# Per-head attention: head pairs and their sums in each strip of the value product, normalised before the output projection

**Profiler page.** The page is one execution under the profiler, slowest core; times in us unless marked ns, Lnnn a source line. Parts: engine busy times, 40 slices in busy tenths (PEclk is TensorE's granted clock), DMA queues, the critical chain, the costliest instruction groups (busy, mean ns, idle before and its releaser), DMA issues. The chain is left out here.

```text
span 1102.3 us, 23053 instructions
## 1 busy us (share of the span) xinstructions
PE 926.5 (84%) x7776; PEld 703.2 (64%) x7777; DVE 557.2 (51%) x1351; ACT 388.9 (35%) x1030; POOL 229.7 (21%) x348
## 2 busy tenths in 40 slices
PE   4888839999997619999993999999668999998477
PEld 2444417777775619999992777777436777777255
DVE  3999944545454504334433455455235665663322
ACT  1444413444443301221220343333224666564511
POOL 2666620000001440000003111111023222320100
PEclk9999958999998559999996999999968999998555
DMA  4893030000000021111114000000000000000001
GB/s 162 311 374 112 19 102 9 13 8 11 7 4 1 11 81 35 38 34 33 38 62 120 11 12 15 10 10 1 8 11 8 9 8 10 7 0 1 0 29 48
DMA packets 40025, 49.10 MB, mean 45 GB/s; under 512 B 6884, under 2 KB 34812, under 8 KB 39976
## 3 DMA queue, kind: packets, MB, share of 16 engines
q1 hardware_dynamic: 36472, 39.46, 11.0%
q0 software_dynamic: 2640, 7.21, 2.0%
q10 hardware_dynamic: 864, 1.77, 0.4%
HBM read 36.07 MB, written 12.34 MB: 44 GB/s over the span
## 5 line engine op out<-in xcount | busy, mean ns | idle before, releaser
L766 DVE TENSOR_REDUCE a_smax<-a_p_s 128x4 f32<-128x512 f32 x128 | 82.0, 683 | 64.8 <-PE a_p_s L889 64.8
L774 DVE TENSOR_SCALAR a_q_t<-a_p_q,constants,a_q_bias 128x128 f32<-128x128 f32 x128 | 43.8, 405 | 100.3 <-PE a_p_q L831 100.3
L706 ACT ACTIVATE a_prob<-a_p_s 128x512 f32<-128x512 f32 x128 | 66.1, 603 | 69.0 <-PE a_p_s L938 69.0
L1267 PEld LDWEIGHTS e_p_h<-e_xs_t,e_w_now 128*128 128x128 f32 x736 | 88.1, 196 | 2.0 <-issue 0.9
L1267 PE MATMUL e_p_h<-e_xs_t,e_w_now 128*128 128x128 f32 x736 | 88.3, 280 | 0.5 <-ACT e_xs_t L1184 0.5
L1253 PE MATMUL e_p_y<-w,e_hidden_t 128*128 x368 | 83.2, 379 | 0.0
L1253 PEld LDWEIGHTS e_p_y<-w,e_hidden_t 128*128 128x128 f32 x368 | 68.2, 190 | 8.5
L1189 ACT ACTIVATE e_hidden_t<-e_p_h,e_b_now 128x128 f32<-128x128 f32 x92 | 26.2, 368 | 112.3 <-PE e_p_h L1267 112.3
L1360 POOL TENSOR_TENSOR p_norm<-p_norm,constants 128x12 f32<-128x12 f32 x16 | 37.1, 2321 | 137.0 <-DVE p_norm L1505 137.0
L170 POOL TENSOR_SCALAR a_rstd<-a_mv 128x1 f32<-128x1 f32 x32 | 6.1, 190 | 281.6 <-DVE a_mv L789 281.6
L1205 DVE TENSOR_SCALAR e_hidden_t<-e_p_h,e_b_now 128x128 f32<-128x128 f32 x92 | 25.9, 344 | 74.1 <-PE e_p_h L1267 74.1
(11 more groups left out here) (278 smaller groups left out, 2090.2 us busy)
## 6 DMA issues: line engine op xcount, KB each, us to landing
w<-in_w_w SPq DMA_DIRECT2D x16, 1024.0 KB, 12.5
tokens_by_expert<-l_zero SPq DMA_DIRECT2D x23, 128.0 KB, 2.7
e_xs<-tokens_by_expert SPq DMA_DIRECT2D x23, 128.0 KB, 2.0
experts_output<-e_y POOLq DMA_DIRECT2D x23, 128.0 KB, 2.0
x<-in_x_seq SPq DMA_DIRECT2D x4, 512.0 KB, 5.2
x_by_sequence<-x SPq DMA_DIRECT2D x16, 128.0 KB, 1.7
x<-x_by_sequence SPq DMA_DIRECT2D x4, 512.0 KB, 6.2
out<-s_result SPq DMA_DIRECT2D x16, 128.0 KB, 1.7
```

The lines of the kernel that those rows point to most:

```text
L706: nc.scalar.activation(prob[:, i, :], p_s[i][:], ACT.Exp).then_inc(exp_ready, 1)
L766: nc.vector.tensor_reduce(smax[:, i, 0:4], halves(p_s[i][:]), AX.X, ALU.max).then_inc(max_ready, 1)
L774: t = nc.vector.tensor_scalar(q_t[:, half, parity], p_q[:, half * P:(half + 1) * P], k.const("parity")[:, parity:parity + 1], q_bias[:, ha ...
L1267: t = nc.tensor.matmul(o, w1_now[:, s, i, j * P:(j + 1) * P], xs_t[:, i, :], start=i == 0, stop=i == KD - 1)
```

**Starting point.**

| what | value |
|---|---|
| three runs | 1098.55, 1098.61, 1106.17 us; median 1098.61 |
| profiled execution | 1104.4 us, span 1102.3 us |
| TensorE, VectorE, ScalarE, GpSimd busy over the span | 84%, 51%, 35%, 21% |
| cross attention, 200 to 340 us | TensorE busy 19.07 to 19.54 of each 20 us, granted clock 1.00 |
| windowed attention, 640 to 780 us | TensorE busy 19.07 to 19.54 of each 20 us, granted clock 1.00 |
| maxima (line 766) | 0.683 us each, mean, 128 of them |
| normalising multiplication (line 799) | 0.425 us each, mean |
| exponentials of the windowed step shown (line 706) | 703.52 to 705.58 us |
| score products start in the two steps shown (line 889) | 271.08 and 707.68 us |

**Reference program.**

```python
x = x + linear_attention(layernorm(x))
x = x + cross_attention(layernorm(x), ctx)          # the change
x = x + routed_experts(layernorm(x))
x = x + windowed_attention(layernorm(x))            # the change
x = x + perceiver(ctx, layernorm(x), mask)
x = x + sentence_experts(x)

# both attentions: 16 heads of 16, D = 256, 16 sequences of 128 tokens
# cross: q from x, k and v from ctx (192 wide), no mask, scale 1/sqrt(16)
# windowed: q, k, v from x; position j seen by i if 0 <= i - j < 64
scores = jnp.einsum('bhqd,bhkd->bhqk', q, k) * scale
attn = jax.nn.softmax(scores, axis=-1)
out = jnp.einsum('bhqk,bhkd->bhqd', attn, v)
out = out.transpose(0, 2, 1, 3).reshape(B, S, D_EMBED)
return out @ Wo + bo
```

**Patch.** The value product puts two heads into one strip of 32 output partitions: the weights of an even head are its 16 value columns and 16 zeros, those of an odd head 16 zeros and its values, and the second accumulates onto the first. A second set of matmuls with weights of ones and zeros (`summed`) writes each head's sum on all 16 partitions of that head, in the other half of the bank. So the product already lies in the order of the output projection's contraction; VectorE takes the reciprocal of the 128x256 sums and multiplies straight into `att_t`. The copy, the turning back, the second turning and its copy are gone. The normalising moves ahead of all four maxima on VectorE, the value product waits for all four exponentials before it starts, and the turning of the next tile's input moves behind the value projection on TensorE.

```diff
--- before.py
+++ after.py
@@ -609,14 +609,12 @@
         q_t = sb("q_t", [P, 2, 2, P])
         q_bias = sb("q_bias", [P, 2, 2])
         k_t = sb("k_t", [P, 2, P])
-        v1 = sb("v1", [P, H, 32])
+        v1, summed = sb("v1", [P, H, 32]), sb("summed", [P, 2, 32])
 
         smax, smax_t = sb("smax", [P, STRIPS, 32]), sb("smax_t", [P, P])
         less = sb("less", [P, 4, P])
         prob = sb("prob", [P, STRIPS, 512])
-        rsum = sb("rsum", [P, H])
-        pv_t = sb("pv_t", [P, 512])
-        att, att_t = sb("att", [P, D]), sb("att_t", [P, KD, P])
+        rsum, att_t = sb("rsum", [P, KD, P]), sb("att_t", [P, KD, P])
 
         p_s = [ps(f"p_s{i}") for i in range(STRIPS)]
         p_in, p_q, p_kv, p_pv = ps("p_in"), ps("p_q"), ps("p_kv"), ps("p_pv")
@@ -631,9 +629,7 @@
         v_ready, v_copied = sem("v_ready"), sem("v_copied")
         s_ready, max_ready, m_ready, m_copied = sem("s_ready"), sem("max_ready"), sem("m_ready"), sem("m_copied")
         st_ready, exp_ready = sem("st_ready"), sem("exp_ready")
-        pv_ready, pvt_copied, turned_back = sem("pv_ready"), sem("pvt_copied"), sem("turned_back")
-        rsum_ready, att_ready, att_t_ready, att_t_copied = (
-            sem("rsum_ready"), sem("att_ready"), sem("att_t_ready"), sem("att_t_copied"))
+        pv_ready, rsum_ready, att_t_ready = sem("pv_ready"), sem("rsum_ready"), sem("att_t_ready")
         o_ready, x_ready = sem("o_ready"), sem("x_ready")
         names = ("xq", "xk", "xv", "xo") if cross else ("aq", "ak", "av", "ao")
         block = ctx.enter_context(nc.Block())
@@ -678,7 +674,11 @@
 
             if not cross:
                 gather(0, 0)
-            nc.gpsimd.memset(v1[:], 1.0).then_inc(one_set, 1)
+            nc.gpsimd.memset(v1[:], 0.0).then_inc(one_set, 1)
+            nc.gpsimd.memset(summed[:], 0.0).then_inc(one_set, 1)
+            pool.wait_ge(one_set, 2)
+            nc.gpsimd.memset(summed[:, 0, 0:HD], 1.0).then_inc(one_set, 1)
+            nc.gpsimd.memset(summed[:, 1, HD:2 * HD], 1.0).then_inc(one_set, 1)
             for n in range(N):
                 if not cross and n + 1 < N:
                     after(pool, x_summed, n)
@@ -689,13 +689,13 @@
 
                 pool.wait_ge(rstd_steps, 2 * N)
                 nc.gpsimd.memset(k.wc[C - P:P, 1, :], 0.0).then_inc(one_set, 1)
-                pool.wait_ge(one_set, 2)
+                pool.wait_ge(one_set, 5)
                 nc.gpsimd.memset(k.up[F1:P], 0.0).then_inc(one_set, 1)
-                pool.wait_ge(one_set, 3)
+                pool.wait_ge(one_set, 6)
 
         @block.scalar
         def _(act):
-            act.wait_ge(one_set, 1)
+            act.wait_ge(one_set, 4)
 
             def work(st):
                 if st.has(3):
@@ -712,20 +712,14 @@
                         t = nc.scalar.activation(k_t[:, half], p_kv[:, D + half * P:D + (half + 1) * P],
                                                  ACT.Identity, bias=k.col(names[1], half))
                     t.then_inc(k_copied, 1)
-                if st.has(3):
-                    n = st.n(3)
-                    act.wait_ge(pv_ready, n + 1)
-                    after(act, turned_back, n)
-                    nc.scalar.copy(pv_t[:], p_pv[:]).then_inc(pvt_copied, 1)
-                    act.wait_ge(att_t_ready, n + 1)
-                    after(act, o_ready, n)
-                    nc.scalar.copy(att_t[:], halves(p_q[:, 0:D])).then_inc(att_t_copied, 1)
                 if st.has(2):
                     n = st.n(2)
                     act.wait_ge(v_ready, n + 1)
                     after(act, pv_ready, n)
-                    nc.scalar.copy(v1[:, :, 0:HD], p_kv[:, 0:D].rearrange("p (h c) -> p h c", c=HD)).then_inc(
-                        v_copied, 1)
+                    by_pair = v1[:].rearrange("p (a b) c -> p a (b c)", b=2)
+                    v_by_pair = p_kv[:, 0:D].rearrange("p (a c) -> p a c", c=2 * HD)
+                    nc.scalar.copy(by_pair[:, :, 0:HD], v_by_pair[:, :, 0:HD])
+                    nc.scalar.copy(by_pair[:, :, 3 * HD:4 * HD], v_by_pair[:, :, HD:2 * HD]).then_inc(v_copied, 1)
                 if st.has(1):
                     n = st.n(1)
                     act.wait_ge(in_ready, n + 1)
@@ -787,20 +781,16 @@
                     after(dve, xn_ready, n)
                     hold(dve, ln, n + 1)
                     nc.vector.bn_aggr(mv[:], stats[:]).then_inc(mv_ready, 1)
-                if st.has(2):
-                    largest(0)
                 if st.has(3):
                     n = st.n(3)
-                    pv = p_pv[:].rearrange("p (h c) -> p h c", c=32)
-                    dve.wait_ge(turned_back, n + 1)
-                    nc.vector.reciprocal(rsum[:], pv[:, :, HD]).then_inc(rsum_ready, 1)
+                    dve.wait_ge(pv_ready, n + 1)
+                    nc.vector.reciprocal(rsum[:], halves(p_pv[:, D:2 * D])).then_inc(rsum_ready, 1)
+                    after(dve, o_ready, n)
                     dve.wait_ge(rsum_ready, n + 1)
-                    after(dve, att_t_ready, n)
-                    nc.vector.tensor_tensor(att[:].rearrange("p (h c) -> p h c", c=HD), pv[:, :, 0:HD],
-                                            rsum[:].unsqueeze(2).to_broadcast([P, H, HD]), ALU.mult).then_inc(
-                        att_ready, 1)
-                if st.has(2):
-                    for i in range(1, STRIPS):
+                    nc.vector.tensor_tensor(att_t[:], halves(p_pv[:, 0:D]), rsum[:], ALU.mult).then_inc(
+                        att_t_ready, 1)
+                if st.has(2):
+                    for i in range(STRIPS):
                         largest(i)
                 if st.has(0):
                     n, s = st.n(0), st.slot(0)
@@ -857,24 +847,16 @@
                     after(pe, x_ready, n)
                     for i in range(STRIPS):
                         hold(pe, exp_ready, STRIPS * n + i + 1)
-                        for j in range(4):
-                            h = 8 * (j // 2) + 2 * i + j % 2
-                            at = 32 * (h % 4)
-                            t = nc.tensor.matmul(p_pv[at:at + 32, h // 4 * P:(h // 4 + 1) * P], v1[:, h, :],
-                                                 prob[:, i, j * P:(j + 1) * P], start=True, stop=True)
+                    for j in range(4):
+                        half, odd = j // 2, j % 2
+                        for part in range(2):
+                            at = part * D + half * P
+                            for i in range(STRIPS):
+                                weights = summed[:, odd, :] if part else v1[:, 8 * half + 2 * i + odd, :]
+                                t = nc.tensor.matmul(p_pv[32 * i:32 * i + 32, at:at + P], weights,
+                                                     prob[:, i, j * P:(j + 1) * P], start=j == 0 and part == 0, stop=odd == 1,
+                                                     skip_group_check=True)
                     t.then_inc(pv_ready, 1)
-                if st.has(1):
-                    n, s = st.n(1), st.slot(1)
-                    pe.wait_ge(xn_ready, n + 1)
-                    after(pe, in_copied, n)
-                    for c in range(KD):
-                        t = nc.tensor.transpose(p_in[:, c * P:(c + 1) * P], xn[:, s, c * P:(c + 1) * P],
-                                                k.const("ident"))
-                    if cross:
-                        pe.wait_ge(token_loaded[s], 16 * (st.use(1) + 1))
-                        nc.tensor.transpose(p_in[:, 2 * P:3 * P], token[:, s, 0:P], k.const("ident"))
-                        t = nc.tensor.transpose(p_in[0:C - P, 3 * P:4 * P], token[:, s, P:C], k.const("ident"))
-                    t.then_inc(in_ready, 1)
                 if st.has(2):
                     n = st.n(2)
                     after(pe, exp_ready, STRIPS * n)
@@ -891,13 +873,6 @@
                                                  skip_group_check=not cross)
                             if j == 3:
                                 t.then_inc(s_ready, 1)
-                if st.has(3):
-                    n = st.n(3)
-                    pe.wait_ge(pvt_copied, n + 1)
-                    for c in range(4):
-                        t = nc.tensor.transpose(p_pv[:, c * P:(c + 1) * P], pv_t[:, c * P:(c + 1) * P],
-                                                k.const("ident"))
-                    t.then_inc(turned_back, 1)
                 if st.has(2):
                     n = st.n(2)
                     o = p_kv[:, 0:D]
@@ -906,14 +881,21 @@
                         t = nc.tensor.matmul(o, in_t[0:rows, chunk, :], wv[0:rows, i, :], start=False,
                                              stop=i == KD - 1)
                     t.then_inc(v_ready, 1)
+                if st.has(1):
+                    n, s = st.n(1), st.slot(1)
+                    pe.wait_ge(xn_ready, n + 1)
+                    after(pe, in_copied, n)
+                    for c in range(KD):
```

(15 more changed lines are left out.)

**Effect.** Change in run time: +1.7%.

The changed kernel took 1122.59 us, the median of four runs (1116.02 to 1123.49), and the kernel before, over the same number, 1101.72 us. The ratio is 1.0174, with a 95% interval of 1.0114 to 1.0234: slower by 1.7%, 20.9 us. The profiled executions span 1120.4 and 1102.3 us, 18.1 us apart.

What follows compares the result with a forecast made beforehand. TensorE's own sequence, waiting at the turning of the maxima, was taken to bound both attention stages. Sixteen steps of each layer add 13.6 + 9.6 = 23 us, less a little, giving 1120 us, range 1106 to 1130.

Steps and rivals of the forecast that it cites:

- the hidden part of the change: VectorE, ahead of all four maxima: the reciprocal takes 256 numbers per partition instead of 16, about 1.9 us.
- The rule for the reciprocal's cost: VectorE's reciprocal: 84 ns more from 4 to 16 numbers, 7 ns each, so 256 take about 1.9 us.
- The matmuls that write the sums: TensorE, both layers: 32 loads add 0.84 us, so the product is ready 2.02 us after its start.
- The removed turns and copies: After the value product: product copy, four transposes back, two transposes of normalised heads with their copy go; no separate size.
- The growth of a step: Value product to turning of the maxima: cross 7.0 against 6.16 us, 0.85 more; windowed about 7.2 against 6.63, 0.6 more.
- The wait of the value product for all four exponentials: Windowed layer, TensorE: the product must wait for the last exponential, 0.2 us.
- The strongest way to end not slower: Reciprocal at VectorE's ordinary pace, 0.42 us: cross saves about 0.3 us a step, windowed loses about 0.4; 1101 us.
- The moved turning of the next input on TensorE: TensorE's remaining work, including the moved transposes, fits under the path through reciprocal and maxima; no size given.

**Why the prediction was right in its total, and which terms were off.**

**The main cause.** The change makes VectorE take the reciprocal of 256 sums per partition instead of 16, because each sum now lies on the 16 partitions of its head. That operation went from 257 to 1758 ns and stands ahead of the four maxima, whose turning TensorE waits for in every step. With a multiplication of the same 256 numbers (0.42 us) in its place, and nothing else changed, the cross step fell from 11.54 to 10.46 us, under the 11.10 of the kernel before, and the kernel took 1097.5 us, 25 under the changed kernel and 4 under the kernel before. Some 19 of the 25 us lie in the steps of the two layers; 6.6 lie behind the attention, where TensorE's clock rose to its full level sooner in that trace, for a reason that is not shown. The other way round, the kernel before with nothing but the reciprocal widened to 256 numbers had steps 1.2 and 1.5 us longer at full clock, and took 1172.2 us. In the windowed layer the reciprocal is not the whole cause: its step grew from 11.74 to 12.13 us and fell only to 11.97 without it, where the scores, behind a product that is 0.9 us longer and starts later, set the maxima's start. The prediction had named the reciprocal as the hidden part of the change and as the reason to forecast slower.

**The rule for the reciprocal's cost: right in kind, a little high in size.** The prediction took the difference between reciprocals of 4 and of 16 numbers per partition, 7 ns for each, and made it 1.9 us for 256. Measured are (1758 - 257) / 240 = 6.25 ns each and 1.76 us. The Trainium skill, "VectorE: DVE Perf Modes", section "First, the fixed hardware budget", says that the reciprocal is an iterative divide with a repeat count of 8. If this is read as eight cycles for each number, at the 0.96 GHz of that page, it gives 8.3 ns for each, an estimate, and about 2.26 us for 256 with the 16 at 257 ns. The trace does not bear out that reading: at 6.25 ns it is six such cycles for each number.

**The matmuls that write the sums: right in size, on the path in full only in the cross layer.** The prediction took 0.84 us for their 32 loads and put them on the path of both layers. Without them the steps fell by 0.87 us in the cross layer and 0.62 in the windowed one, and the kernel took 1089.6 us.

**The removed turns and copies: right that they were worth something, right that it would not be enough.** With neither sum matmuls nor reciprocal the kernel took 1069.2 us, 32 under the kernel before, and its steps of 9.64 and 11.10 us say the same, 33 us in 16 of each. The added parts take back 53 us by the totals and 47 by the steps. In steps, the reciprocal alone gives 1.08 us in the cross layer and 0.16 in the windowed one, the sums alone 0.87 and 0.62, and both together 1.90 and 1.03. In the windowed layer both together give more than the two by themselves, since with one of them gone the step at once meets another bound: the scores (done at 718.11 us, the maxima starting at 718.13, with the reciprocal gone), or VectorE's statistics of the next tile, right behind which the reciprocal starts with the sums gone.

**The growth of a step: the term that was mis-sized.** The prediction added 0.85 us to a cross step and 0.6 to a windowed one, 23 us in 32 steps. Measured are 11.54 against 11.10 us and 12.13 against 11.74, so 0.44 and 0.4, 13 us over the two layers. In the cross layer the stretch from the product to the turning of the maxima grew by 0.59 (6.75 against 6.16), not 0.85: the reciprocal was 0.14 shorter, and the four maxima and the hand-offs together some 0.1. And the stretch behind it shrank by 0.15, from 4.94 to 4.79 us, which the prediction took as fixed: the turning used to queue behind the output product, whose array work was still running, and now meets an idle TensorE, so that the scores for the exponentials begin 0.26 instead of 0.41 us after it. In the windowed layer the stretch up to the product grew by 0.25 (5.36 against 5.11), which is the wait for the last exponential, and the one from there to the turning by only 0.14 (6.77 against 6.63), where the prediction had 0.2 and 0.4. The predicted 1120 us lay near the measured 1122.6 all the same, and that was luck in part. The prediction had nothing for the drains of the pipelines (about 1.7 us more in the trace), nor for the 1.2 us that the profiled execution lost before the changed code, nor for some 2.3 us of other small differences. And it started from 1098.6 us, the median of three executions of a kernel that took from 1098.6 to 1106.2; with a fourth the median is 1101.7. The total was better than its terms.

**The wait of the value product for all four exponentials: seen, its price only read from the trace.** In a windowed step TensorE stood idle 0.24 us before the product until the last exponential, as foreseen (0.2). With the product ordered by strip, each strip waiting for its own exponentials alone, the kernel took 1242.7 us because passes to one strip did not overlap, so the price was not measured by itself.

**The strongest way to end not slower, a reciprocal of 256 numbers at the 0.42 us of VectorE's other operations:** its condition was false, since the reciprocal took 1.76 us. Its steps were too dear: it had the cross layer save 0.3 us a step and the windowed one lose 0.4, and with an operation at that pace in the reciprocal's place the cross step saved 0.64 against the kernel before and the windowed one lost 0.23. Its time was 1101 us; that kernel took 1097.5, some 6 of it saved by the clock behind the attention.

**The moved turning of the next input on TensorE: no part in it.** With that turning back at its old place the cross step stayed at 11.54 us, the windowed one was 0.1 longer, and the kernel took 1122.7.

**What to carry to other kernels.**

A layout that spares a transpose can replicate a small vector across partitions; price every operation on it by numbers per partition, and the reciprocal apart from the rest, from two rows of different width. Here 256 numbers cost 1.76 us where a multiplication of them costs 0.42. When the work of an engine off the path grows, look at what stands behind it in its program order: VectorE's maxima had waited 64.8 us in all for the scores, and with the wide reciprocal ahead of them 7.3. The slack was used up, and the step grew by what went beyond it. And read a change's price from one step at one clock before trusting a total.

**What the hardware did that was not expected.**

- Strips of 32 columns overlapped only when the order let them. 64 passes (a load and its matmul each) with 128 moving columns took 1.9 us when four strips took turns and 5.9 us when 16 in a row went to one strip, and the whole kernel 1242.7 instead of 1122.6 us. The Trainium skill, "TensorEngine Tiling (Array Packing)", section "Key Properties", says that different tiles can load and multiply in parallel; this trace agrees, and shows the other side: passes to one tile followed each other at 0.11 us. Four strips in strict turn were not needed: the kernel before gave its passes to two strips in turn and then to the other two, and 32 of them took 0.84 us.
- The granted clock fell in the middle of steps without a change in the work. With the reciprocal alone widened in the kernel before, TensorE's loads waited 1.5 to 1.6 and 0.7 us within a step of the cross layer, and its mean clock was 0.83 to 0.98 of 2.4 GHz over stretches of 20 us, with parts at 1.2 GHz; steps of 12.3 us became up to 14.4 us. Some steps with the same waits kept the full clock, so what decides is not shown. The changed kernel, with one gap of 1.26 us in a cross step, kept 1.00 in the middle of both layers. Of the 71 us by which that kernel was slower, the steps at full clock account for 43; the clock, with what the steps don't cover, is the other 28.
